# q rotated from PSUM on VectorE, and a new order of turns, products and exponentials in a decoder layer

### Which function is being tuned?

```python
q = (h @ w_qc @ w_qup).reshape(b, t, H, D).transpose(0, 2, 1, 3)
q = _rms(_rope(q, cos, sin), q_norm_w)          # rope on the first 64 of 128 elements
...
sw_k = _rope(_rms(h @ w_k, k_norm_w), cos, sin)
sw_v = h @ w_v
sws = jnp.einsum('bhtd,bsd->bhts', q, sw_k) / np.sqrt(D).astype(np.float32)
sws = jnp.where(mask, sws, -jnp.inf)
p_full = jax.nn.softmax(jnp.concatenate([sws, sink], axis=-1), axis=-1)
sw_out = jnp.einsum('bhts,bsd->bhtd', p_full[..., :t], sw_v)
...
x = _layernorm(x + attn); x = _layernorm(x + scan); x = _layernorm(x + ffn)
```

### Which lines change?

Five things, all in the loop of units. VectorE's rope reads q from PSUM (ps_q) after q_mm, and ScalarE copies only the 64 elements of each head that are not rotated, in one copy, after rope. On ScalarE the order in iteration n becomes evac_qT, evac_pT, exp(n-1), then evac_q(n+1) and the squares, which are in two halves around evac_vg. On TensorE q_turn(n) and p_turn(n-2) stand ahead of q_mm(n+1). The output product final stands at the end of odd iterations in place of the start of even ones. On VectorE ln_b stands right after rope, ahead of sums. The semaphore counts follow. The diff:

```diff
--- before.py
+++ after.py
@@ -485,18 +485,17 @@
 
 
             def evac_q(u):
-                for c in range(2):
-                    act.wait_ge(s_q_mm, 2 * u + c + 1)
-                    if u >= 2:
-                        act.wait_ge(s_qT_t, 2 * (u - 1))
-                    nc.scalar.copy(qs[:, u % 2, 4 * c:4 * c + 4],
-                                   ps_q[:, c * 512:(c + 1) * 512].rearrange("p (h d) -> p h d", d=D)) \
-                        .then_inc(s_qs, 1)
-
-            def square_q(u):
+
+                act.wait_ge(s_rope, u + 1)
+                if u >= 2:
+                    act.wait_ge(s_qT_t, 2 * (u - 1))
+                nc.scalar.copy(qs[:, u % 2, :, ROT:], ps_q[:].rearrange("p (h d) -> p h d", d=D)[:, :, ROT:]) \
+                    .then_inc(s_qs, 1)
+
+            def square_q(u, half):
                 if u >= 2:
                     act.wait_ge(s_q_r, u - 1)
-                for h in range(HALF):
+                for h in range(4 * half, 4 * half + 4):
                     c = KT + HALF * u + h
 
                     act.wait_ge(s_k_ss if c < KT + 2 else s_q_ss, c - 1 if c < KT + 2 else c - 1 - KT)
@@ -582,7 +581,8 @@
                 nc.scalar.copy(e_hi[:, cols], e_raw[:, cols]).then_inc(s_ehi, 1)
 
             evac_q(0)
-            square_q(0)
+            square_q(0, 0)
+            square_q(0, 1)
             act.wait_ge(s_wqup_lo1, 1)
             nc.scalar.copy(k_raw[:], key_rows(ps_s[:, KT * D:], D)).then_inc(s_k_raw, 1)
             act.wait_ge(s_v_mm, 1)
@@ -599,16 +599,12 @@
             for n in range(UNITS):
                 if n == 4:
                     evac_r(3)
-                if 0 < n < UNITS - 1:
-                    evac_q(n + 1)
+                if n:
+                    evac_qT(n)
                 if n == 1:
                     evac_r(1)
                 if n >= LAG:
                     evac_pT(n - LAG)
-                if n:
-                    evac_qT(n)
-                if n + 1 < UNITS:
-                    square_q(n + 1)
                 if n >= 1:
                     exp(n - 1)
                 if n == UNITS - 1:
@@ -617,8 +613,14 @@
                     fill_slots(n - 4)
                 if n >= 6 and n % 2 == 0:
                     evac_x2((n - 6) // 2, ps_p)
+                if 0 < n < UNITS - 1:
+                    evac_q(n + 1)
+                if n + 1 < UNITS:
+                    square_q(n + 1, 0)
                 if n % 2 == 0:
                     evac_vg(n // 2)
+                if n + 1 < UNITS:
+                    square_q(n + 1, 1)
                 if n in W_EARLY:
                     split_s(W_EARLY[n])
                 if n == 3:
@@ -810,7 +812,7 @@
                 pe.wait_ge(s_wqup_hi, hf + 1)
                 pe.wait_ge((s_wqup_lo0, s_wqup_lo1)[hf], 1)
                 if u >= 1:
-                    pe.wait_ge(s_qs, 2 * u)
+                    pe.wait_ge(s_qs, u)
                     pe.wait_ge(s_q_ss, HALF * u)
                 else:
                     pe.wait_ge(s_qc_hi, 1)
@@ -822,6 +824,7 @@
 
             def q_turn(u):
                 pe.wait_ge(s_rot, u + 1)
+                pe.wait_ge(s_qs, u + 1)
                 if u % 2 == 1:
                     pe.wait_ge(s_vg_tok, u // 2 + 1)
                 if u >= 1:
@@ -937,14 +940,10 @@
             q_turn(0)
             q_mm(1)
             for n in range(UNITS):
-                if n >= 4 and n % 2 == 0:
-                    final((n - 4) // 2)
                 if n == 4:
                     scan_turn(3)
-                if 0 < n < UNITS - 1:
-                    q_mm(n + 1)
-                if n == 1:
-                    scan_turn(1)
+                if n:
+                    q_turn(n)
                 if n >= LAG:
                     if n >= 7 and n % 2 == 1:
                         pe.wait_ge(s_x2hi, (n - 7) // 2 + 1)
@@ -953,8 +952,10 @@
                     if n == 8:
                         pe.wait_ge(s_kT, 2)
                     p_turn(n - LAG)
-                if n:
-                    q_turn(n)
+                if 0 < n < UNITS - 1:
+                    q_mm(n + 1)
+                if n == 1:
+                    scan_turn(1)
                 if n == 1:
                     block_step(0)
                 if n == 2:
@@ -979,12 +980,14 @@
                 if n == 2:
                     block_step(3)
                 if n == UNITS - 1:
-                    pe.wait_ge(s_qs, 2 * UNITS)
+                    pe.wait_ge(s_qs, UNITS)
                     pe.wait_ge(s_q_ss, UNITS * HALF)
                     places(0, ps_q[:, CHUNK:])
                 scores(n)
                 if n == 2:
                     pv(0)
+                if n >= 3 and n % 2 == 1 and n < UNITS - 1:
+                    final((n - 3) // 2)
                 if n == 0:
                     vg_mm(0)
                     scan_turn(0)
@@ -1192,6 +1195,8 @@
 
             def rot(u):
                 pool.wait_ge(s_rope, u + 1)
+                if u >= 2:
+                    pool.wait_ge(s_qT_t, 2 * (u - 1))
                 nc.gpsimd.tensor_tensor(qs[:, u % 2, :, 0:ROT], q_a[:, u % 2], q_b[:, u % 2], ALU.add) \
                     .then_inc(s_rot, 1)
 
@@ -1370,10 +1375,10 @@
             h = ROT // 2
 
             def rope(u):
-                dve.wait_ge(s_qs, 2 * (u + 1))
+                dve.wait_ge(s_q_mm, 2 * (u + 1))
                 if u >= 2:
                     dve.wait_ge(s_rot, u - 1)
-                q = qs[:, u % 2]
+                q = ps_q[:].rearrange("p (h d) -> p h d", d=D)
                 tt(q_a[:, u % 2], q[:, :, 0:ROT], bc(cos_sb[:].unsqueeze(1), [P, HALF, ROT]), ALU.mult)
                 tt(q_b[:, u % 2, :, 0:h], q[:, :, h:ROT], bc(sin_sb[:, 0:h].unsqueeze(1), [P, HALF, h]), ALU.mult)
                 tt(q_b[:, u % 2, :, h:ROT], q[:, :, 0:h], bc(sin_sb[:, h:ROT].unsqueeze(1), [P, HALF, h]),
@@ -1583,6 +1588,10 @@
                     block_copy(2, skvT[:], ps_o[:, 0:BATCH], s_skv)
                 if n + 1 < UNITS:
                     rope(n + 1)
+                if n >= 4 and n % 2 == 0:
+                    if n == 4:
+                        dve.wait_ge(s_r1, 4)
+                    ln_b((n - 4) // 2)
                 if n == 0:
                     scan(0)
                 if n == 2:
@@ -1601,10 +1610,6 @@
                 if n == 14:
                     route_b(0)
                     route_halves(0)
-                if n >= 4 and n % 2 == 0:
-                    if n == 4:
-                        dve.wait_ge(s_r1, 4)
-                    ln_b((n - 4) // 2)
                 if n in (4, 5, 6):
                     (k_norm, k_rope, k_weight)[n - 4](1)
                 scale(n)
```

### What did one profiled run look like?

How to read it: one execution, slowest core, us unless ns; L and a number is a source line. 1 busy time by engine, 2 the same in 40 slices (tenths; PEclk the granted TensorE clock), 3 DMA queues, 4 the chain that set the end, 5 groups by cost and what they waited for, 6 DMA issues and landing times.

```text
span 273.5 us, 6098 instructions
## 1 busy us (share of the span) xinstructions
PE 235.0 (86%) x1909; PEld 191.3 (70%) x1925; DVE 175.0 (64%) x408; ACT 165.1 (60%) x544; POOL 168.8 (62%) x187
## 2 busy tenths in 40 slices
PE   6999669797898878689965899999899999999950
PEld 2657456676677766578764687788699999998940
DVE  0357977849999797679688983687333333323781
ACT  2489875989788968688755433332355555552124
POOL 8384867787899697978966986570044444442044
PEclk9999999999999999999999999999999999999995
DMA  6980301208599976556059299323423433113704
GB/s 202 388 297 4 77 0 32 48 15 230 165 239 287 275 202 174 160 147 151 0 115 251 70 244 304 111 82 88 136 85 119 122 120 101 59 58 106 261 17 137
DMA packets 59438, 38.81 MB, mean 142 GB/s; under 512 B 35888, under 2 KB 55088, under 8 KB 59408
## 3 DMA queue, kind: packets, MB, share of 16 engines
q1 hardware_dynamic: 38928, 23.30, 29.8%
q10 hardware_dynamic: 18608, 9.89, 12.3%
q0 software_dynamic: 1872, 5.25, 5.4%
HBM read 18.05 MB, written 16.18 MB: 125 GB/s over the span
## 4 chain that ended last, share of the span: by engine, by line
PE 45%; DVE 18%; POOL 15%; ACT 12%; issue 6%; DMA 3%; ACTq 0%; SPq 0%; POOLq 0%; DVEq 0%
ACT junk L503 5%; PE ps_s L1031 5%; PE ps_p L1078 4%; PE ps_o L1078 3%; PE ps_q L1057 3%; PE ps_q L1058 3%; PE ps_q L1059 3%; PE ps_q L729 3%; ACT xT_sb L512 3%; DMA xT_sb<-xT_in 3%; PE ps_q L731 2%; PE ps_q L730 2%; DVE l_sb L1421 2%; POOL s_sb L1210 2%; POOL s_ex L1203 2%
## 5 line engine op out<-in xcount | busy, mean ns | idle before, releaser
L1261 POOL DMA_INDIRECT picked<-ye,xg x23 | 22.0, 958 | 42.8 <-ACT ye L668 42.5
L503 ACT ACTIVATE junk<-ps_q 128x128 f32<-128x128 f32 x128 | 33.8, 329 | 0.0
L503 ACT ACTIVATION_READ_ACCUMULATOR junk<-ps_q 128x1 f32 x128 | 31.9, 260 | 0.0
L1157 POOL TENSOR_TENSOR q_r<-q_r,nhalf 128x8 f32<-128x8 f32 x16 | 27.9, 1741 | 1.3
L1195 POOL TENSOR_TENSOR qs<-q_a,q_b 128x512 f32<-128x512 f32 x16 | 22.3, 1394 | 10.0 <-DVE q_b L1379 10.0
L492 ACT COPY qs<-ps_q 128x512 f32<-128x512 f32 x32 | 18.4, 593 | 12.5 <-PE ps_q L731 11.1
L1651 DVE TENSOR_TENSOR xg_lo<-ps_t,xg_hi 128x256 fp32r<-128x256 f32 x23 | 9.8, 424 | 24.4 <-ACT xg_hi L647 24.4
L1031 PE MATMUL ps_s<-sw_dn,s_sb 128*128 128x256 f32 (+1 forms) x96 | 24.3, 385 | 0.5 <-DVE s_sb L1640 0.3
L1210 POOL TENSOR_TENSOR s_sb<-s_ex,l_sb 128x512 f32<-128x512 f32 x16 | 18.4, 1149 | 9.4 <-DVE l_sb L1423 9.2
L1254 POOL DMA_INDIRECT slots<-x2x,row x16 | 17.5, 1096 | 9.4 <-DVE row L1518 5.5
L639 ACT ACTIVATE act_g<-ps_q 128x256 f32<-128x256 f32 (+3 forms) x18 | 8.2, 457 | 23.7 <-PE ps_q L731 23.7
(11 more groups left out here) (245 smaller groups left out, 719.4 us busy)
## 6 DMA issues: line engine op xcount, KB each, us to landing
slots<-pad ACTq DMA_DIRECT2D x8, 1024.0 KB, 4.9
vg<-vg_tok SPq DMA_DIRECT2D x32, 128.0 KB, 2.9
xg<-slots SPq DMA_DIRECT2D x23, 136.0 KB, 2.1
yy<-picked SPq DMA_DIRECT2D x4, 512.0 KB, 5.4
sw_raw<-wffn_in SPq DMA_DIRECT2D x6, 256.0 KB, 4.8
e_raw<-wffn_in SPq DMA_DIRECT2D x16, 88.0 KB
xT_sb<-xT_in SPq DMA_DIRECT2D x2, 512.0 KB, 5.7
w_raws<-w_qup_in SPq DMA_DIRECT2D x2, 512.0 KB, 8.2
```

Of the source, the lines that this page charges most:

```text
L503: nc.scalar.activation(junk[:, c % 2], ps_q[:, h * D:(h + 1) * D], ACT.Square, accum_out=q_ss[:, u % 2, h:h + 1]).then_inc(s_q_ss, 1)
L1157: return nc.gpsimd.tensor_tensor(dst, dst, nhalf[0:rows, 0:dst.shape[-1]], ALU.pow)
L1261: nc.gpsimd.indirect_dma_start(out=picked, out_offset=bass.IndirectOffsetOnAxis(ap=xg[:, i % XB, HID:HID + 1].bitcast(U32), axis=0), in_=y ...
```

### How fast was the old version?

| what | value |
|---|---|
| time, median of 3 | 276.14 us |
| profiled execution, its own time | 276.0 us |
| span in the profile | 273.5 us |
| TensorE busy | 235.0 us (86%) |
| VectorE busy | 175.0 us (64%) |
| GpSimd busy | 168.8 us (62%) |
| ScalarE busy | 165.1 us (60%) |
| 90 to 105 us of the span: TensorE, VectorE, ScalarE, GpSimd busy | 12.90, 12.87, 12.50, 12.51 us |

### What was expected?

A one-unit cycle through ScalarE and GpSimd bounds the loop: 6.4 us, with extras 6.8 and 8.5, so 15.3 a pair against 14.56, 4.4 us more over six pairs, before prologue and late units; forecast 280 us, between 271.5 and 286.

### Faster or slower?

The kernel now needs 0.97% more time.

The changed kernel took 279.04 us (median of 7, 277.44 to 283.04) against 275.92 us: ratio 1.0097, interval [1.0054, 1.0139], about 3 us slower. The ratio leaves out the two longest executions (282.31 and 283.04 us); the first of them is the profiled one, with a span of 280.5 us and 3.3 us above the median, so its rows show where the time goes, not how much of it a usual execution loses.

A forecast was written before the change was run, and what follows sets the result against it.

The forecast's parts named there:

- slower by over 1%: The case that the changed kernel takes over 1% longer than the kernel before; chance 0.55.
- the 1% that was given 0.22: The case that the changed kernel's time stays within 1% of the kernel before; chance 0.22.
- The new cycle: Unit loop, ScalarE and GpSimd: squares, power for row scale, sub_max, exponential, copy of q in series; 6.4 us before extras.
- The old cycle: Unit loop before: exponential, sums, GpSimd's normalising, p's turn, ScalarE's evictions, squares, next exponential; 14.56 us for two units.
- 15.3 us for two units of the new cycle: Unit loop after the change: 6.8 us for one unit and 8.5 for an even one, against 14.56 a pair before.
- 4.4 us over six pairs: Unit loop: the loss forecast over some six pairs, at 15.3 us a pair against 14.56.
- The prologue: Work ahead of the unit loop: the forecast loss was stated before what it and the late units change; no size given.
- The engines' terms: Per unit in series: power 1.77 us, sub_max 1.25, exponential 0.70, copy of q 0.60, squares 2.06.
- the strongest way to a faster kernel: VectorE's rope and GpSimd stop blocking each other, power and sub_max run shortest: 13.7 us a pair, 271 us.
- The issues' term: ScalarE's DMA issues, counted with small steps and semaphore hops: perhaps 0.4 us added to every unit.

### Why was the prediction right, and which terms were not?

The prediction was 280 us, from 271.5 to 286, with slower by over 1% the likeliest (0.55); measured are 279.04 us and 1.0097 [1.0054, 1.0139], right in time and direction, though the loss itself lies just inside the 1% that was given 0.22. The new cycle that it named is there; that the sum came so near is in part luck, as the terms below show.

*The main cause.* ScalarE's new order puts the exponential of unit n-1, and with it two DMA issues, ahead of the copy and the squares of n+1, while on GpSimd sub_max(n-1), which feeds that exponential, stands behind the row scale that needs all squares of n. That closes a cycle of one unit, squares, row scale, sub_max, exponential, issues, copy, squares, and the issues are what makes it longer than the old one: in the profiled executions the same four units took 29.44 us before (75.09 to 104.53, exponential to exponential), 29.19 with the issues behind the squares (72.28 to 101.47) and 32.14 in the changed kernel (75.08 to 107.22), of which 15.18 for two with short issues (0.60 and 0.62 us) and 16.96 for two with a long one (2.47). With the issues alone moved behind the squares the kernel took 276.52 us, 1.0009 [0.9989, 1.0029] of the kernel before; with each cut in two in its place 292.87 us, while the same cut in the old order gave 280.79. So the runs show the place of the issues to be the cause. That they cost so much because they stand in that cycle is read from the chain; opening the cycle, with sub_max ahead of the row scale, brought 276.99 us, 1.0051 [1.0027, 1.0076], and that interval overlaps the changed kernel's.

*The new cycle was forecast and is there.* The chain of the changed kernel goes through its members in the order named (90.26 to 107.22), and ScalarE's idle time ahead of the exponentials rose from 3.6 to 13.4 us between 60 and 146 us.

*The old cycle was read less well.* It was said to go from the exponential's sums over GpSimd's normalising to p's turn. In the 14.56 us that were measured it goes from the sums over ln_b, scale, rope and the output product to q's products and p's turn (90.72 to 101.06); the normalising stands on it in the unit before (1.24 us at 84.49). And 14.56 is a short pair. The prediction put 15.3 us for two units of the new cycle against it, 4.4 us over six pairs; but the five pairs from 60.59 to 136.09 took 14.50, 14.88, 14.56, 16.37 and 15.19, where the longest holds GpSimd's table of numbers. Against the mean of the other four, 14.78, the 15.3 gives 3.1 us over six pairs.

*The prologue was left at nothing.* The forecast was made "before what the prologue and the late units change". The changed kernel's exponential that starts at 57.79 us started at 60.59 before, a lead of 2.8 us; in the profiled execution it is gone at 75.08 us, and the last exponential of the loop stands 7.0 us behind (155.94 against 148.92). With the issues moved the lead stays at 2.0 to 3.5 us as far as the exponential at 125.20, and the last one is still 1.2 us ahead.

*The engines' terms were too large.* The prediction took means of the kernel before: 1.77 for the power, 1.25 for sub_max, 0.70 for the exponential. In the changed kernel they took 1.65, 1.06 and 0.64, 0.385 us a unit less. The means of the first two held waiting: VectorE's rope and GpSimd had held each other up, as two rows of the kernel before show (start, us, engine, line, instruction, idle before):

```profile
95.45 1.43 POOL L1203 TENSOR_TENSOR s_ex<-s_raw,m_sb 128x520 f32<-128x520 f32 x1 [0.53 <-DVE m_sb L1414]
95.89 1.28 DVE L1378 TENSOR_TENSOR q_b<-qs,tab_sb 128x256 f32<-128x256 f32 x1
```

Between 60 and 146 us seven of the eleven sub_max took 1.29 to 1.43 us, all beside rope, one of whose instructions then took 1.28 us instead of 0.42; the other four took 1.05 or 1.06, as all do in the changed kernel, where rope beside them keeps its 0.41. Three of the eleven powers took 2.06 to 2.17 us, all with rope beside them, and the others 1.64 to 1.67. The exponential's 0.70 held an overlap: it started while the squares still ran (89.97, squares to 90.16), and where ScalarE stood idle ahead of it, at 113.42, it took 0.64 before too. Rope's three instructions fell from 2.16 to 1.52 us (722 + 762 + 671 ns to 692 + 415 + 414) when q came from PSUM; before, between 60 and 146 us, they were:

```profile
L1378 DVE TENSOR_TENSOR q_b<-qs,tab_sb 128x256 f32<-128x256 f32 x10 | 7.6, 762 | 0.0
L1377 DVE TENSOR_TENSOR q_a<-qs,tab_sb 128x512 f32<-128x512 f32 x10 | 7.2, 722 | 0.0
L1379 DVE TENSOR_TENSOR q_b<-qs,tab_sb 128x256 f32<-128x256 f32 x10 | 6.7, 671 | 0.0
```

The Trainium skill, SBUF — State Buffer, section "SBUF: two separate sides", says that a VectorE instruction with two SBUF inputs and a GpSimd one that reads SBUF take a shared pair of ports one after the other; these durations agree. The prediction named this as the strongest way to a faster kernel, at 271 us; the works did run at their shortest, but the time went into new waits (VectorE 21.9 us ahead of rope, for q's products).

*The issues' term was too small.* They were in "perhaps 0.4 to every unit" together with small steps and semaphore hops, 0.8 a pair. The issues alone added 1.0 to a pair where they were short (15.18 against 14.20 us with them moved) and 2.0 where one was long (16.96 against 14.99). In the profile an issue on the chain holds ScalarE 0.60 to 2.47 us, and the kernel's 18 issues last 13.6 us. The Trainium skill, DMA: Bandwidth & Descriptors, section "Rules for kernel authors", says that spreading DMAs over engines "only saves sequencer issue time"; that time is what this kernel pays for, as ScalarE's 7.9 us of idle time behind issues shows (5.1 + 2.8, between 60 and 146 us; 1.0 before).

So the errors cancelled. With the works at their measured times the prediction's 15.3 a pair would have been 14.5 (less twice 0.385), no more than the old 14.56, and the kernel with the issues moved came near that (14.20 us from the exponential at 72.28 to that at 86.48, 14.99 for the next two units). An old pair that was too short made the forecast loss too large; the prologue's gain, which makes it smaller, and the long issues and the clock behind them, which make it larger, were left out.

*TensorE's clock was left out.* In the profiled execution of the changed kernel TensorE waits 3.52 us for vg's copy, which had waited for an issue of 2.16 us, and runs at half its clock afterwards (granted 0.50 from 112.0 to 118.8 us). Timeline of TensorE, 104 to 120 us (start, us, engine, line, instruction, idle before):

```profile
108.50 1.15 PE L856 MATMUL ps_s<-kT,xT_sb 128*64 128x64 f32 x32 [0.16 <-issue]
113.17 1.94 PE L837 MATMUL ps_t<-tab_sb,qs 128*128 128x128 f32 x8 [3.52 <-ACT vg_tok L545]
114.91 1.06 PE L867 MATMUL ps_p<-tab_sb,s_sb 128*128 128x128 f32 x4
```

The page's row of the granted clock, in 40 slices, has its 5 in the slice from 112 us, and an 8 and a 7 in those from 49 and 133:

```profile
PEclk9999999899999999599799999999999999999995
```

The eight turns took 1.94 us at the level of 1.2 GHz; at 2.4 GHz, later at 130.07, they took 1.07. From q's turn to the end of q's products that is 5.4 us (113.17 to 118.54) against 2.9 (130.07 to 132.96), 2.5 us on the chain. A wait doesn't always bring this: after one of 3.01 us that ended at 96.51 the clock stayed at 1.00. Over the whole loop, 44 to 148 us, the kernel before was granted 1.00.

In the profiled executions of the kernels in the new order the clock granted from 44 to 160 us falls as the time grows: 0.99 with the issues moved (274.3 us), 0.97 with sub_max first (276.92), 0.96 with both (279.3), 0.94 in the changed kernel (282.31), 0.91 with each of its issues cut in two (293.11). The kernel before was granted 1.00 at 276.0 us, and with its issues cut 0.99 at 281.62, so the clock doesn't set the time alone. No run holds the clock and changes the rest, so what it adds by itself is not shown. Some loss is there at a like clock too: two executions of the changed kernel with a mean clock of 0.977 and 0.979 over the span took 278.69 and 277.44 us, and five of the kernel before with 0.979 took 274.48 to 275.68. How much of a usual execution's 3.1 us is the issues themselves and how much the clock behind them was not separated, nor why some issues last 2.5 us and others 0.6. Also open: with both edits, issues behind the squares and sub_max first, the kernel took 279.24 us, 1.0111 [1.0057, 1.0165], so the two gains don't add; half-clock stretches of TensorE go with a good part of that, but the cause was not isolated.

### What carries over to other kernels?

When an instruction is moved ahead in one engine's list, follow what it waits for through the other lists: in-order engines turn a wait that had a unit's slack into a cycle of one unit, and everything between its members, DMA issues too, is then paid in full. Put DMA issues where their engine waits anyway. And size a cycle by each instruction's shortest time beside its mean, since a change that ends a contention also ends what the means held of it, and take the old length from several turns of the loop.

### What did the runs show that was not expected?

- A DMA issue in ScalarE's list lasts 0.38 to 2.47 us, and smaller pieces didn't last less in proportion: 18 issues took 9.8 us in the kernel before, 36 of half the bytes 23.8 us.
- ScalarE's order alone, in the kernel before, cost 36 us (312.37 against 276.21 us), nearly twelve times what the whole change cost.
- In one execution a wait of TensorE of 3.52 us for a late copy was followed by work at half its clock, which took 2.5 us more; a wait of 3.01 us in the same execution was not.
- Moving sub_max ahead of the row scale brought the changed kernel from 279.04 to 276.99 us, and with the DMA issues behind the squares, where it stood at 276.52, the same swap took it to 279.24.
